# Taking three or four key tiles of each of three heads off TensorE in the last layer of a graph-attention kernel

## The chip, the cores and the metric

One Trainium2 chip, all 8 cores. Each core works on one of the 8 graphs of the batch, with no exchange between cores. The metric is the device time in microseconds of the slowest core.

## What is computed

Four graph layers in a row, each followed by a residual sum and a layer norm; x is 1024 nodes by 128 features per graph, adj a 1024 x 1024 matrix of 0 and 1. The change is in the last layer alone:

```python
Wh = jnp.einsum('bnf,hfd->bhnd', x, W)          # 4 heads of 32
ei = jnp.einsum('bhnd,hd->bhn', Wh, a1)
ej = jnp.einsum('bhnd,hd->bhn', Wh, a2)
e = ei[:, :, :, None] + ej[:, :, None, :]
e = jnp.where(e > 0, e, ALPHA * e)              # ALPHA = 0.2
e = jnp.where(adj[None, None] > 0, e, MASK_VAL)
att = jax.nn.softmax(e, axis=-1)
h = jnp.einsum('bhij,bhjd->bhid', att, Wh)
return jax.nn.elu(h)
```

## The kernel before, in words

All engines run one instruction stream each, in the order written down by hand, and meet through semaphores. In the last layer (`heads(3)` on each engine) the scores lie transposed, keys in the 128 partitions and queries along the free axis. A unit s is one key tile j = s % 8 (128 keys) for one half c of the queries (512) of head n = s // 16; so a head has 16 units, 8 key tiles for half 0 and then 8 for half 1, and the layer has 64.

For a unit the argument of the exponential is mask minus the query's shift plus the leaky relu of query term plus key term, written so that one maximum or one relu does the leaky part. TensorE (`scores(s)`) adds the mask tile by a bf16 product with an identity (`add_mask`, line 1211) and minus the shift row by a product with `sel` (line 1226), into one of RING = 4 banks of PSUM. In the units that `by_act` names, ScalarE has put the relu of the query terms in the bank before (`relu`, line 800) and takes the exponential from PSUM (`exps`, line 813). In the others, the ones in the table SETTLED, VectorE forms the argument from the query terms `si8`, a column of the key terms and the bank (`settle`, line 1743), and ScalarE takes the exponential from the result. The probabilities go to 16 slots in SBUF, and TensorE weighs the values with them, two units at a time, five units behind (`weigh_pair`, line 1257). When a half is through, VectorE copies the sums (`half_done`, line 1760, in step tt = 13 of its own head for half 0 and tt = 5 of the next head for half 1), TensorE turns them back (`turn_back`, line 1268) and VectorE divides (`half_scaled`, lines 1770 to 1772).

Between its units VectorE also finds the shift of the next head: eight maxima over 1024 neighbours (`take_max`, line 1434, query terms plus mask, from SBUF), placed by the table MAX_NEXT at steps tt = 0, 2, 3, 5, 8, 9, 10, 12 of heads 1 and 2, and `find_shift` (lines 1450 and 1451) for half 0 at tt = 5 and half 1 at tt = 12 (9 and 13 in head 0). SyncE's queue then places the shift as a row: `place_shift` issues four small DMAs for each half (line 483), the halves one after the other, and after them it loads the query terms of the next head into all partitions (`load_rows`, line 477, 512 KB) and once the terms for the maxima of head 3 (`load_keys`, line 471). The rows come from a DRAM tensor `row_d`, which the same queue wrote at line 467. GpSimd prepares the masks early (lines 572 and 575), restores the diagonal of `mask_t` (line 587), makes eight small products at the end of head 0 (line 592) and then has nothing but two additions near the end (line 597).

The loop on VectorE:

```python
for s in range(total + lag + 1):
    if s < total and not by_act(layer, s):
        settle(s)
    ...
    if s < total and n + 1 < units:
        if tt in MAX_NEXT[n]:
            take_max(layer, MAX_NEXT[n][tt], n + 1)
        if tt in FIND_NEXT[n]:
            find_shift(layer, n + 1, FIND_NEXT[n][tt])
    e = s - lag - 1
    if e >= 0 and e % BLOCKS == BLOCKS - 1:
        half_done(e)
```

Of the kernel before, what the change touches and what calls it, by code (L numbers as in the profile page):

```python
# [99 lines left out]
def build(nc, t):  # L100
    with ExitStack() as ctx:
# [106 lines left out]

        shmx = sb("shmx", [P, 4])
# [5 lines left out]
        nshift = sb("nshift", [P, 2, BLOCKS])  # L215
# [8 lines left out]
        s_split = sem("s_split")  # L224
# [14 lines left out]
        s_at_again = sem("s_at_again")  # L239
# [70 lines left out]
        s_keys = [sem(f"s_keys{n}") for n in range(H)]  # L310
        s_si8 = [sem(f"s_si8{n}") for n in range(H)]
        s_place = [[sem(f"s_place{n}{c}") for c in range(2)] for n in range(H)]
# [78 lines left out]

        def by_act(layer, s):
            return s % TILES not in SETTLED[layer][s // TILES]
# [4 lines left out]
        def settled(layer, s):  # L398
            return s + 1 - bent(layer, s)
# [4 lines left out]
        def need_bank(eng, layer, s):  # L404

            e = s - RING
            if e >= 0 and by_act(layer, e):
                eng.wait_ge(s_exp[layer], e + 1)
            elif e >= 0:
                eng.wait_ge(s_settle[layer], settled(layer, e))  # L410
# [37 lines left out]
        def _(sp):  # L448
# [24 lines left out]
            def load_rows(n):  # L473

                need(sp, s_score[3], TILES * (n - 1))
                sp.wait_ge(s_stored[1], 16 * 2)
                sp.dma_start(si8[3][n], row_d[1, n:n + 1, :].to_broadcast([P, NODES])).then_inc(s_si8[n], 16)

            def place_shift(n, c):

                sp.wait_ge(s_shift[3], 2 * n + c + 1)
                for it in blocks(c):
# [25 lines left out]
        def _(pool):  # L508
# [57 lines left out]
            for j in range(BLOCKS):  # L566
                if j == RELOAD_AT:
                    pool.wait_ge(s_clip, 2 * QUADS)
                    for k in range(BLOCKS):
                        pool.dma_start(mask_t[:, k, :], t["adj_t"][k * P:(k + 1) * P, :]).then_inc(s_at_again, 16)  # L570
# [22 lines left out]
            pool.wait_ge(s_spare, BLOCKS)  # L593
            for c in range(2):
# [5 lines left out]
        def _(act):  # L600
# [189 lines left out]
            def heads(layer):  # L790
                total = TILES * HEADS[layer]

                def relu(s):
# [6 lines left out]
                    act.activation(ps[:, s % RING, :], si8[layer][n][:, cut(c)], ACT.Relu,  # L800
                                   bias=cols[layer][:, n, 3, j:j + 1]).then_inc(s_relu[layer], 1)

                def exps(s):
                    n, j, r = s // TILES, s % BLOCKS, s % DEEP
                    if by_act(layer, s):
                        act.wait_ge(s_score[layer], s + 1)
                        src, bias = ps[:, s % RING, :], cols[layer][:, n, 4, j:j + 1]
# [54 lines left out]
        def _(pe):  # L862
# [329 lines left out]
            def heads(layer):  # L1192
                wide = F // HEADS[layer] + 1
# [19 lines left out]
                def scores(s):  # L1213
                    n, tt = s // TILES, s % TILES
                    c, j, r = tt // BLOCKS, tt % BLOCKS, s % RING
# [22 lines left out]
                def weigh(s):  # L1238
# [5 lines left out]
                    for it in range(IB):  # L1244
                        acc = ps[:, 6 - 2 * c + it // 2, it % 2 * wide:(it % 2 + 1) * wide]
# [4 lines left out]
                def weigh_pair(s):  # L1250
# [4 lines left out]
                    pe.wait_ge(s_exp[3], s + 2)  # L1255
# [24 lines left out]
                for s in range(total + lag):  # L1280
                    if s < total:
# [49 lines left out]
        def _(dve):  # L1331
# [106 lines left out]
            def find_shift(layer, n, c):  # L1438
# [12 lines left out]
                dve.scalar_tensor_tensor(nshift[:, n % 2, at], best, SLOPE, shift[:, at], ALU.mult, ALU.max  # L1451
# [270 lines left out]
            def heads(layer):  # L1722
# [10 lines left out]
                def settle(s):  # L1733
# [3 lines left out]
                    elif s % TILES < RING:  # L1737
                        dve.wait_ge(s_si8[n], 16)
                    dve.wait_ge(s_score[layer], s + 1)
# [144 lines left out]
```

## Time and profile before

| What | us |
|---|---|
| median of 3 runs (338.6 to 340.09) | 338.82 |
| the profiled execution, its own time | 338.75 |
| its span, slowest core (the others 333.2 to 336.4) | 337.0 |
| TensorE busy (share of the span) | 276.4 (82%) |
| VectorE busy | 264.4 (78%) |
| ScalarE busy | 215.3 (64%) |
| GpSimd busy | 126.3 (37%) |
| line 1743, settle, 128x512, mean of one (25 on the loaded query terms) | 0.744 |
| line 813, exponential 128x512 from PSUM, mean of one (42) | 0.677 |

The span is the time on the core from its first to its last instruction; the remaining 1.75 us of the execution lie around it. Times inside the trace are microseconds from the start of that span. Busy time is an engine's work without waits. An instruction's own duration is often a little longer than the distance to the next one's start, because one begins while the other drains; where work follows work, the distance between starts is the cost.

### The profile page before, as it was taken

How to read it: one execution, taken by the hardware profiler on the slowest of the kernel's cores; microseconds unless marked ns; L12 is line 12 of the kernel's file. 1: busy time of each engine (PE TensorE's matmuls, PEld its weight loads, DVE VectorE, ACT ScalarE, POOL GpSimd, SP SyncE). 2: the span in 40 equal slices, each digit the busy share in tenths (PEclk: the TensorE clock that was granted, in tenths of full speed). 3: DMA queues.
4: the chain of work that ended last, by engine and by line, in shares of the span. 5: the costliest groups of instructions: out<-in, count | busy, mean ns of one | idle time of the engine just before them, and what ended most of it. 6: DMA issues, size and time to landing. Idle time of an engine off the chain costs nothing.

```text
span 337.0 us, 5901 instructions; the slowest of 8 cores (333.2 to 337.0 us)
## 1 busy us (share of the span) xinstructions
PE 276.4 (82%) x2063; PEld 148.3 (44%) x2063; DVE 264.4 (78%) x627; ACT 215.3 (64%) x354; POOL 126.3 (37%) x130
## 2 busy tenths in 40 slices
PE   3889999677298899997997799974988989899950
PEld 2432333114135677775765459942422333233320
DVE  3689999976978989999886481789359878886664
ACT  2478999573147878876853177541766787778623
POOL 2743564545699999998100010100006400001100
PEclk9979999799679999999999589998779999999995
DMA  5684564002407920000000000000070401000002
GB/s 115 82 141 103 81 92 65 0 2 61 127 0 93 196 58 2 3 2 0 2 2 3 0 0 3 0 1 6 12 179 1 125 2 45 19 2 0 1 0 62
DMA packets 12530, 14.23 MB, mean 42 GB/s; under 512 B 4979, under 2 KB 7539, under 8 KB 12502
## 3 DMA queue, kind: packets, MB, share of 16 engines
q0 software_dynamic: 3840, 7.08, 13.9%
q1 hardware_dynamic: 8230, 6.58, 7.6%
q8 instruction: 16, 0.26, 0.3%
q10 hardware_dynamic: 432, 0.21, 0.3%
q14 instruction: 12, 0.10, 0.2%
HBM read 17.19 MB, written 0.59 MB: 53 GB/s over the span
## 4 chain that ended last, share of the span: by engine, by line
PE 43%; DVE 18%; issue 11%; ACT 5%; DVEq 0%; ACTq 0%
PE ps L1115 7%; PE ps L1257 5%; PE ps L1105 4%; PE ps L1125 4%; PE ps L1246 4%; PE ps L1211 4%; PE ps L1226 3%; DVE vf L1434 3%; DVE arena L1640 2%; PE ps L962 2%; PE ps L1268 2%; DVE bns L1459 2%; DVE mask_n L1743 2%; PE ps L983 1%; ACT ps L800 1%
## 5 line engine op out<-in xcount | busy, mean ns | idle before, releaser
L813 ACT ACTIVATE arena<-mask_n,cols 128x512 f32<-128x512 f32 x38 | 27.3, 724 | 26.4 <-DVE mask_n L1743 26.3
L782 ACT ACTIVATE arena<-arena,shmx 128x1024 f32<-128x1024 f32 x32 | 36.8, 1150 | 5.9 <-DVE shmx L1640 5.0
L1640 DVE CUSTOM_DVE_ANT_0 arena<-ps,mask_n 128x1024 f32<-128x1024 f32 x32 | 38.9, 1216 | 0.2
L1562 DVE SCALAR_TENSOR_TENSOR arena<-ps,mask_t 128x1024 f32<-128x1024 f32 x32 | 37.5, 1214 | 1.4 <-PE ps L1002 1.2
L1211 PE MATMUL ps<-mask_t,ident_b 128*128 128x512 bf16 x80 | 31.7, 396 | 7.9 <-ACT ps L800 7.9
L715 ACT ACTIVATE arena<-arena 128x1024 f32<-128x1024 f32 x32 | 32.6, 1049 | 3.5 <-DVE arena L1562 3.1
L1257 PE MATMUL ps<-arena,v 128*33 128x512 f32 x128 | 34.2, 617 | 0.0
L1115 PE MATMUL ps<-ident,arena 128*128 128x128 f32 x256 | 33.7, 274 | 0.3 <-ACT arena L753 0.3
L1434 DVE CUSTOM_DVE_ANT_0 vf<-qs,adj_n 128x1024 bf16<-128x1024 f32 x24 | 29.1, 1224 | 4.1 <-DMA qs<-row_d 3.0
L1115 PEld LDWEIGHTS ps<-ident,arena 128*128 128x128 f32 x256 | 29.2, 140 | 5.8 <-issue 2.1
L572 POOL TENSOR_SCALAR adj_n<-adj_n 128x1024 bf16<-128x1024 bf16 x8 | 29.4, 3671 | 3.6 <-DVE mask_n L1581 3.0
L575 POOL TENSOR_SCALAR mask_t<-mask_t 128x1024 bf16<-128x1024 bf16 x8 | 29.0, 3627 | 0.6
L813 ACT ACTIVATE arena<-ps,cols 128x512 f32<-128x512 f32 x42 | 28.2, 677 | 0.2 <-PE ps L1226 0.2
L1226 PE MATMUL ps<-rowst,sel 128*128 128x512 f32 x48 | 27.6, 602 | 0.0
L1105 PE MATMUL ps<-ks,qs 96*128 96x512 f32 x64 | 23.9, 456 | 4.1 <-DVE shmx L1640 3.7
L1743 DVE SCALAR_TENSOR_TENSOR mask_n<-ks,cols,ps 128x512 f32<-128x512 f32 x25 | 18.3, 744 | 10.5 <-PE ps L1226 7.0
L549 POOL TENSOR_TENSOR cT<-cT,arena 128x512 f32<-128x512 f32 x13 | 16.7, 1281 | 25.7 <-DVE arena L1576 25.7
L1647 DVE COPY arena<-ps 128x512 f32<-128x512 f32 x32 | 22.0, 688 | 5.0 <-PE ps L1115 4.8
L1211 PEld LDWEIGHTS ps<-mask_t,ident_b 128*128 128x128 bf16 x80 | 8.3, 104 | 39.3 <-issue 16.0
L592 POOL TENSOR_SCALAR arena<-vtot,alone 128x128 f32<-128x128 f32 x8 | 8.8, 1114 | 41.2 <-ACT vtot L680 41.2
L753 ACT ACTIVATE arena<-ps 128x512 f32<-128x512 f32 x32 | 19.1, 597 | 7.9 <-PE ps L1115 7.6
L597 POOL TENSOR_TENSOR cT<-cT,arena 128x384 f32<-128x384 f32 x2 | 2.0, 1004 | 49.4 <-DVEq L1776 49.4
(183 smaller groups left out, 574.4 us busy)
## 6 DMA issues: line engine op xcount, KB each, us to landing
mask_t<-in_adj_t POOLq DMA_DIRECT2D x16, 256.0 KB, 9.0
adj_n<-in_adj_n POOLq DMA_DIRECT2D x8, 256.0 KB, 4.7
qs<-row_d SPq DMA_DIRECT2D x3, 512.0 KB, 6.4
ks<-row_d SPq DMA_DIRECT2D x3, 512.0 KB, 4.3
ks<-flat SPq DMA_DIRECT2D x12, 64.0 KB, 2.9
qs<-flat POOLq DMA_DIRECT2D x12, 64.0 KB, 2.7
qs<-flat SPq DMA_DIRECT2D x12, 64.0 KB, 5.6
x<-in_x SPq DMA_DIRECT2D x2, 256.0 KB, 5.6
```

What stands on the lines that cost most here:

```text
L572: pool.tensor_scalar(adj_n[:, j, :], adj_n[:, j, :], 0.0, -BIG, ALU.is_le, ALU.mult).then_inc(s_mask3, 1)
L715: act.activation(prob0[:, n % 3, 2 * g:2 * g + 2, :], arg0[:, (2 * n + g) % 3, :, :], ACT.Exp, scale=2.0 * CLIP).then_inc(s_exp0, 1)
L782: act.activation(prob1[:, n % RING1, :], prob1[:, n % RING1, :], ACT.Exp, scale=-1.0, bias=shmx[:, n % 4:n % 4 + 1], accum_out=den[:, n:n ...
L813: act.activation(prob[:, r, :], src, ACT.Exp, bias=bias).then_inc(s_exp[layer], 1)
L1105: mm = pe.matmul(ps[:, 2 * (n % 2) + k, :], qs[0:3 * D, h, i * P:(i + 1) * P], ks[0:3 * D, h, cut(k)], start=True, stop=True)
L1115: mm = pe.transpose(ps[:, 4 + k, m * P:(m + 1) * P], prob1[:, n % RING1, j * P:(j + 1) * P], ident[:, :])
L1211: pe.matmul(bank, ident_b[:, :], mask_t[:, j, cut(c)], start=opens, stop=False, skip_group_check=True)
L1226: pe.matmul(ps[:, r, :], sel[:, :], rows_of[layer][n][:, cut(c)], start=False, stop=True, skip_group_check=True).then_inc(s_score[layer], 1)
L1257: pe.matmul(ps[ODD * k:ODD * k + W3, 6 + c, :], v3[:, n, j + k, :], prob[:, (s + k) % DEEP, :], start=j == 0, stop=j == BLOCKS - 2, skip_g ...
L1434: dve.tensor_tensor_reduce(junk[:, maxima[layer][0] % 2, 0:terms.shape[1]], terms, mask, 1.0, LOWEST, ALU.add, ALU.max, accum_out=to).then ...
L1562: dve.scalar_tensor_tensor(arg0[:, (2 * n + g) % 3, :, :], ps[:, at:at + 2, :], -0.5, mask_t[:, j, cut(c)].unsqueeze(1).to_broadcast([P, 2 ...
L1640: dve.tensor_tensor_reduce(prob1[:, n % RING1, :], pf[:, 2 * (n % 2) * HALF:(2 * (n % 2) + 2) * HALF], mask_n[:, i, :], 1.0, -LEAST, ALU.a ...
```

## The change

A table WIDE names three or four key tiles of heads 1 to 3. Their units, for both halves of the queries, get no bank, no mask and no row on TensorE and no relu on ScalarE. Instead SyncE writes the placed shift row of a head to DRAM and reads it back into all partitions (`spread_shift`), GpSimd subtracts it from the mask of a tile over all 1024 queries (`mask_less_shift`, two buffers), VectorE adds the leaky part in one operation (`settle_wide`, in the step before the tile's first unit) and ScalarE takes one exponential for both halves. The four banks go round among the units that are left. The table SETTLED is cut at the same time, and GpSimd waits for the reloaded mask tile by tile. The diff, its counting of semaphores left out:

```diff
-THIRD = (1, 4, 6, 9, 12, 15)
-SETTLED = {2: (EVEN,), 3: ((7, 9, 11, 13, 15), THIRD, THIRD, (0, 1, 3, 4, 6, 7, 9, 10, 11, 12, 13, 14, 15))}
+WIDE = {1: (5, 6, 7), 2: (4, 6, 7), 3: (3, 5, 6, 7)}
+SETTLED = {2: (EVEN,), 3: ((7, 9, 11, 13, 15), (14,), (14,), (1, 4, 9, 12))}
...
+        shift_d = nc.dram_tensor("shift_d", (H, NODES), F32, kind="Internal").ap()
+        lowered = k0[:, :, :].bitcast(F32)
+        minus = [vf[1][:, :, :].rearrange("p t f -> p (t f)"), v2[:, :, :].rearrange("p t f -> p (t f)")[:, 0:NODES]]
...
+        def wide(layer, s):
+            return layer == 3 and s % BLOCKS in WIDE.get(s // TILES, ())
...
-            return s % TILES not in SETTLED[layer][s // TILES]
+            return s % TILES not in SETTLED[layer][s // TILES] and not wide(layer, s)
...
+        scored = {layer: [s for s in range(TILES * HEADS[layer]) if not wide(layer, s)] for layer in (2, 3)}
+        wides = [s for s in range(TILES * HEADS[3]) if wide(3, s) and s % TILES < BLOCKS]
...
+        def bank_at(layer, s):
+            return place_of(layer, s) % RING
+
+        def exped(layer, s):
+            s = s - BLOCKS if wide(layer, s) and s % TILES >= BLOCKS else s
+            return sum(not (wide(layer, e) and e % TILES >= BLOCKS) for e in range(s + 1))
...
             def place_shift(n, c):
 
                 sp.wait_ge(s_shift[3], 2 * n + c + 1)
+                if n >= 2:
+                    sp.wait_ge(s_score[3], place_of(3, TILES * (n - 1) - 1) + 1)
                 for it in blocks(c):
                     sp.dma_start(rows_of[3][n][0:1, it * P:(it + 1) * P].bitcast(F32),
                                  nshift[:, n % 2, it:it + 1]).then_inc(s_place[n][c], 16)
+
+            def spread_shift(n):
+
+                for c in range(2):
+                    sp.wait_ge(s_place[n][c], 16 * IB)
+                sp.dma_start(shift_d[n:n + 1, :], rows_of[3][n][0:1, :].bitcast(F32)).then_inc(s_kept, 16)
+                sp.wait_ge(s_kept, 16 * n)
+                need(sp, s_minus, sum(e < TILES * (n - 1) for e in wides))
+                sp.dma_start(lowered[:, n % 2, :], shift_d[n:n + 1, :].to_broadcast([P, NODES])).then_inc(s_lowered[n], 16)
...
             for n in range(1, H):
                 for c in range(2):
                     place_shift(n, c)
+                spread_shift(n)
                 if n + 1 < H:
                     load_rows(n + 1)
...
-            pool.wait_ge(s_at_again, 16 * BLOCKS)
             for j in range(BLOCKS):
+                pool.wait_ge(s_at[j], 16 * 2)
...
+            def mask_less_shift(k):
+                n, j = wides[k] // TILES, wides[k] % BLOCKS
+                pool.wait_ge(s_lowered[n], 16)
+
+                need(pool, s_wide, k - 1)
+                pool.tensor_tensor(minus[k % 2], mask_t[:, j, :], lowered[:, n % 2, :], ALU.subtract).then_inc(s_minus, 1)
+
+            pool.wait_ge(s_unlooped, BLOCKS)
+            pool.wait_ge(s_av[2], TILES)
+            for k in range(len(wides)):
+                mask_less_shift(k)
...
+                    if wide(layer, s):
+                        k = wides.index(s)
+                        act.wait_ge(s_wide, k + 1)
+                        need(act, s_av[layer], s + BLOCKS - DEEP + 1)
+                        act.activation(prob[:, r:r + BLOCKS + 1:BLOCKS, :],
+                                       first_si8[:, k % 2, :].rearrange("p (c n) -> p c n", n=HALF), ACT.Exp,
+                                       bias=cols[layer][:, n, 1, j:j + 1]).then_inc(s_exp[layer], 1)
+                        return
...
-                    exps(s)
-                    r = s - 1 + RING
-                    if r < total and by_act(layer, r):
-                        relu(r)
+                    if not wide(layer, s) or s in wides:
+                        exps(s)
+                    if not wide(layer, s):
+                        at = place_of(layer, s) - 1 + RING
+                        if at < len(scored[layer]) and by_act(layer, scored[layer][at]):
+                            relu(scored[layer][at])
...
-                    pe.wait_ge(s_exp[3], s + 2)
+                    pe.wait_ge(s_exp[3], max(exped(3, s), exped(3, s + 1)))
...
-                    if s < total:
+                    if s < total and not wide(layer, s):
...
+                def settle_wide(k):
+                    n, j = wides[k] // TILES, wides[k] % BLOCKS
+                    dve.wait_ge(s_si8[n], 16)
+                    dve.wait_ge(s_minus, k + 1)
+                    if k == 0:
+
+                        dve.wait_ge(s_relu[3], bent(3, TILES - 1))
+                    elif k >= 2:
+                        dve.wait_ge(s_exp[3], exped(3, wides[k - 2]))
+                    dve.scalar_tensor_tensor(first_si8[:, k % 2, :], si8[3][n], cols[3][:, n, 2, j:j + 1], minus[k % 2],
+                                             ALU.max, ALU.add).then_inc(s_wide, 1)
...
-                    if s < total and not by_act(layer, s):
+                    if s < total and not by_act(layer, s) and not wide(layer, s):
                         settle(s)
+                    if layer == 3 and s + 1 in wides:
+                        settle_wide(wides.index(s + 1))
```

## Rows read from the trace of the kernel before

**Rows 1.** Busy time by engine from first score to first score of heads 1, 2, 3.
```profile
261.90:282.20 20.30, 18.29 (x81) 6.32 (x82) 17.17 (x36) 16.06 (x27) 3.01 (x4) 1.00 0.20 53
282.20:301.70 19.50, 18.14 (x81) 6.32 (x82) 15.87 (x33) 15.33 (x26) 0.00 (x0) 1.00 0.11 28
301.70:320.70 19.00, 19.00 (x86) 6.41 (x85) 13.19 (x25) 13.27 (x22) 2.01 (x2) 1.00 0.02 1
```

**Rows 2.** Timeline of TensorE in head 2 (start, duration, engine, line).
```profile
297.09 0.39 PE L1211 MATMUL ps<-mask_t,ident_b 128*128 128x512 bf16 x1
...
298.11 1.05 PE L1257 MATMUL ps<-arena,v 128*33 128x512 f32 x4
```

**Rows 3.** Timeline of VectorE at units 17 to 20 of the layer.
```profile
265.73 0.16 DVE L1770 TENSOR_SCALAR rden<-ps 128x4 f32<-128x4 f32 x1
...
266.68 1.23 DVE L1434 CUSTOM_DVE_ANT_0 vf<-qs,adj_n 128x1024 bf16<-128x1024 f32 x1 [0.25 <-DVE cT L1772]
...
267.83 1.22 DVE L1434 CUSTOM_DVE_ANT_0 vf<-qs,adj_n 128x1024 bf16<-128x1024 f32 x1
...
268.98 0.75 DVE L1743 SCALAR_TENSOR_TENSOR mask_n<-ks,cols,ps 128x512 f32<-128x512 f32 x1
...
269.63 1.22 DVE L1434 CUSTOM_DVE_ANT_0 vf<-qs,adj_n 128x1024 bf16<-128x1024 f32 x1
```

**Rows 4.** Timeline of the shifts of heads 1 to 3, placing, last matmuls; landing.
```profile
261.84 0.16 DVE L1451 SCALAR_TENSOR_TENSOR nshift<-top,shift 128x4 f32<-128x4 f32 x1
262.04 2.36 SPq L483 DMA_DIRECT2D qs<-nshift  x4
...
281.51 0.16 DVE L1451 SCALAR_TENSOR_TENSOR nshift<-top,shift 128x4 f32<-128x4 f32 x1
...
282.31 0.74 DVE L1743 SCALAR_TENSOR_TENSOR mask_n<-ks,cols,ps 128x512 f32<-128x512 f32 x1
...
301.78 0.16 DVE L1451 SCALAR_TENSOR_TENSOR nshift<-top,shift 128x4 f32<-128x4 f32 x1
...
321.69 1.91 PE L1257 MATMUL ps<-arena,v 128*33 128x512 f32 x8
...
DMA to landing us min/median/max: 1.9/2.0/2.1
```

**Rows 5.** Row to DRAM, and landing of 512 KB: three at once, two, alone.
```profile
240.34 0.73 SPq L467 DMA_DIRECT2D row_d<-arena  x2
...
241.93 0.35 SPq L471 DMA_DIRECT2D qs<-row_d  x1
...
DMA to landing us min/median/max: 6.4/6.4/6.4
...
DMA to landing us min/median/max: 4.3/4.3/4.3
...
DMA to landing us min/median/max: 3.6/3.6/3.6
```

**Rows 6.** GpSimd: group of line 549, then timeline beside VectorE's maxima.
```profile
L549 POOL TENSOR_TENSOR cT<-cT,arena 128x512 f32<-128x512 f32 x13 | 16.7, 1281 | 25.7 <-DVE arena L1576 25.7
...
257.17 0.60 POOL L592 TENSOR_SCALAR arena<-vtot,alone 128x128 f32<-128x128 f32 x1
257.29 1.32 DVE L1434 CUSTOM_DVE_ANT_0 vf<-qs,adj_n 128x1024 bf16<-128x1024 f32 x1
257.75 2.39 POOL L592 TENSOR_SCALAR arena<-vtot,alone 128x128 f32<-128x128 f32 x1
258.54 1.21 DVE L1434 CUSTOM_DVE_ANT_0 vf<-qs,adj_n 128x1024 bf16<-128x1024 f32 x1
```

**Rows 7.** Group of line 715: an exponential of 128x1024 from SBUF.
```profile
L715 ACT ACTIVATE arena<-arena 128x1024 f32<-128x1024 f32 x32 | 32.6, 1049 | 3.5 <-DVE arena L1562 3.1
```

**Rows 8.** Granted clock after a near-idle stretch, and a weighing at half clock.
```profile
234.00:236.00 2.00, 1.59 (x5) 0.36 (x4) 1.86 (x9) 1.30 (x2) 0.00 (x0) 0.50 0.03 8
...
248.69 1.80 PE L1257 MATMUL ps<-arena,v 128*33 128x512 f32 x4
```

More of the change, by code:

```diff
@@ L309, in build @@
         s_qkeys_ps = sem("s_qkeys_ps")
-        s_keys = [sem(f"s_keys{n}") for n in range(H)]
-        s_si8 = [sem(f"s_si8{n}") for n in range(H)]
-        s_place = [[sem(f"s_place{n}{c}") for c in range(2)] for n in range(H)]
+        s_kept = sem("s_kept")
+        s_lowered = [None] + [sem(f"s_lowered{n}") for n in range(1, H)]
+        s_minus = sem("s_minus")
+        s_wide = sem("s_wide")
+        s_keys = [None] + [sem(f"s_keys{n}") for n in range(1, H)]
+        s_si8 = [None] + [sem(f"s_si8{n}") for n in range(1, H)]
+        s_place = [None] + [[sem(f"s_place{n}{c}") for c in range(2)] for n in range(1, H)]
         EVENTS = {
@@ L398, in settled @@
         def settled(layer, s):
-            return s + 1 - bent(layer, s)
+            return sum(not wide(layer, e) and not by_act(layer, e) for e in range(s + 1))
         def arg_at(layer, s):
@@ L404, in need_bank @@
         def need_bank(eng, layer, s):
[L406 to L409, printed above, removed]
+            at = place_of(layer, s) - RING
+            if at < 0:
+                return
+            e = scored[layer][at]
+            if by_act(layer, e):
+                eng.wait_ge(s_exp[layer], exped(layer, e))
+            else:
                 eng.wait_ge(s_settle[layer], settled(layer, e))
@@ L481, in place_shift @@
                 sp.wait_ge(s_shift[3], 2 * n + c + 1)
+                if n >= 2:
+                    sp.wait_ge(s_score[3], place_of(3, TILES * (n - 1) - 1) + 1)
                 for it in blocks(c):
@@ L799, in relu @@
                     need_bank(act, layer, s)
-                    act.activation(ps[:, s % RING, :], si8[layer][n][:, cut(c)], ACT.Relu,
+                    act.activation(ps[:, bank_at(layer, s), :], si8[layer][n][:, cut(c)], ACT.Relu,
                                    bias=cols[layer][:, n, 3, j:j + 1]).then_inc(s_relu[layer], 1)
@@ L1192, in heads @@
             def heads(layer):
-                wide = F // HEADS[layer] + 1
+                width = F // HEADS[layer] + 1
                 total, lag = TILES * HEADS[layer], LAGS[layer]
@@ L1214, in scores @@
                     n, tt = s // TILES, s % TILES
-                    c, j, r = tt // BLOCKS, tt % BLOCKS, s % RING
+                    c, j, r = tt // BLOCKS, tt % BLOCKS, bank_at(layer, s)
                     if j == 0 and n == 0:
@@ L1736, in settle @@
                         dve.wait_ge(s_ev["si"], ev("si", layer, c))
-                    elif s % TILES < RING:
+                    else:
                         dve.wait_ge(s_si8[n], 16)
-                    dve.wait_ge(s_score[layer], s + 1)
-                    need(dve, s_exp[layer], max((e + 1 for e in range(s) if not by_act(layer, e)
+                    dve.wait_ge(s_score[layer], place_of(layer, s) + 1)
+                    need(dve, s_exp[layer], max((exped(layer, e) for e in scored[layer] if e < s and not by_act(layer, e)
                                                  and settled(layer, e) <= settled(layer, s) - RING), default=0))
                     dve.scalar_tensor_tensor(arg[:, arg_at(layer, s), :], si8[layer][n][:, cut(c)],
-                                             cols[layer][:, n, 2, j:j + 1], ps[:, s % RING, :], ALU.max, ALU.add
+                                             cols[layer][:, n, 2, j:j + 1], ps[:, bank_at(layer, s), :], ALU.max, ALU.add
                                              ).then_inc(s_settle[layer], 1)
+                def settle_wide(k):
[8 more added lines that the diff above has]
+                                             ALU.max, ALU.add).then_inc(s_wide, 1)
                 def half_done(s):
```

19 lines of the change are left out of this document (10 added, 9 removed).

## The prediction, written before the changed kernel had been run

> **What bounds the kernel now.** I read the busy times by head first. Each head is 16 units (one key tile, one query half), and the change touches heads 1 to 3, which take 20.3, 19.5 and 19.0 us of the profiled core [rows 1]. TensorE is busy 18.3, 18.1 and 19.0 of these, VectorE 17.2, 15.9 and 13.2, ScalarE 16.1, 15.3 and 13.3. TensorE is the fullest, VectorE close behind in heads 1 and 2, GpSimd only 3.0, 0 and 2.0. Then the timeline of TensorE in head 2: two scores (mask and row, lines 1211 and 1226) start at 297.09, their weighing of values follows at 298.11 [rows 2], and two weighings in a row take 1.91 at 321.69 [rows 4]. So a unit's score costs TensorE 0.51 us and the weighing of a pair 0.96. Third, the queues are in order and one row of numbers joins the heads: head n+1 needs its shift, which VectorE finishes in step 13 of head 0 and in step 12 of heads 1 and 2. The reader is to see when: I call the ends of line 1451 T1 = 262.0, T2 = 281.7, T3 = 301.9 [rows 4]. The last long run of matmuls starts at 321.69 and ends at 323.6 [rows 4]; what follows it (statistics, output) is not touched.
>
> **What is removed.** Twenty units lose their score: 6, 6 and 8 in heads 1 to 3, so 20 x 0.51 = 10.2 us of TensorE. VectorE had 25 settles in heads 1 to 3 (6, 6 and 13) and keeps four, all in head 3: the 14 still listed for heads 1 and 2 is in a wide tile. Ten wide operations replace them. Each is 128x1024 with two SBUF inputs, like the maxima of line 1434, which follow one another at 1.15 us (266.68, 267.83) [rows 3]; 21 settles at 0.65 (268.98 to 269.63) are 13.7, ten wide ones 11.5. ScalarE turns 20 exponentials into ten of 1024, about 1.05 us each by line 715 [rows 7]. So by busy time all engines gain a little. None of that decides, if the wide tiles come late.
>
> **What is added, as a chain.** The first wide tile of a head needs, one after another: the shift placed in a row (four small DMAs), the row written to DRAM, the row read back into 128 partitions, GpSimd's subtraction, VectorE's wide operation.
> - Placing: SP issues four from 262.04 in 2.36 us, so the last starts 1.8 after T1, and it lands 2.0 later [rows 4]: 3.85 us after T.
> - To DRAM: the two writes of line 467 start at 240.34 over 0.73 us, the second near 240.64, and what waits for them is issued at 241.93 [rows 5]: 1.3 us. The new write has one row of 4 KB.
> - Back, 512 KB: 6.4 us where two others follow within a microsecond, 4.3 with one behind it, 3.6 alone [rows 5]. After the change load_rows(2) and load_keys(3) follow in head 1, load_rows(3) in head 2, nothing in head 3; so I take 6.4, 4.3, 3.6. The bounds for each are 3.6 and 6.4.
> - GpSimd: an addition of 128x512 takes 1.28 us at line 549 [rows 6]; 128x1024 is estimated at 2.5. A bf16 input is taken as no dearer; nothing above 512 is shown.
> Sums from T to the first difference ready: 14.1, 12.0 and 11.3 us.
>
> A rule bears on the write. The trace has 1.3 us from issue to use for a small write to DRAM. The Trainium skill (DMA: Bandwidth & Descriptors, Anatomy of one DMA) gives a DMA a fixed part of about 2.0 us, the receipt of a write to HBM the heaviest share. By that the sum would be 0.7 higher in each head, 2.1 in all; its figure was fitted on GpSimd's DMAs, and I keep 1.3.
>
> **Who waits.** VectorE reaches step 20, where settle_wide(0) stands, at 268.98 (the old settle of unit 20) [rows 3]. The difference is ready at 262.0 + 14.1 = 276.1. Everything behind it on VectorE stands still for 7 us: the maxima of the next head, its shift, and the copy (half_done) for which TensorE's turn_back waits. ScalarE stands at exps(21) likewise. Since the next shift is found behind the wide operations, the wait comes back in every head and nothing catches up: it is a loop.
>
> **GpSimd beside VectorE.** The differences after the first are made while VectorE works. The rows show what that does. A small GpSimd operation (line 592) takes 0.60 us at 257.17, but 2.39 us at 257.75, when VectorE runs two maxima with both inputs in SBUF back to back (257.29 and 258.54, until 259.75); it ends 0.39 after they do [rows 6]. So I take it that GpSimd stands still while VectorE has two SBUF inputs, as maxima and wide operations have. The other bound is that it runs on undisturbed.
>
> **The sum**, from the moment A when a head's first difference is ready (maxima and wide 1.15, difference 2.5; find_shift 0.4, two operations of 0.2 by their starts, and half_done 0.6, which lies with the second of them between 281.51 and 282.31 [rows 4]; half_scaled 0.95, 265.73 to 266.68 [rows 3]):
> - Head 1 (tiles 5, 6, 7): wide 1.15; second difference 3.65; wide 4.8; maximum 5.95; third difference 8.45 (find_shift and half_done beside it); wide 9.6; four maxima, half_scaled, find_shift: 15.55. T2 = 276.1 + 15.6 = 291.7, 10.0 later than now.
> - Head 2 (4, 6, 7) has one more maximum between: wide 1.15; maximum 2.3; difference 4.8; wide 5.95; maximum 7.1; difference 9.6; wide 10.75; the rest 16.7. T3 = 291.7 + 12.0 + 16.7 = 320.4, 18.5 later.
> - Head 3 (3, 5, 6, 7), no maxima: wide 1.15, 4.8, 8.45, 12.1; exponential 13.15; then TensorE weighs five pairs (4.8) and turns back once (1.0 at most, as eight small matmuls): 19.0. The end of matmuls is 320.4 + 11.3 + 19.0 = 350.7 instead of 323.6: 27.1 later.
> TensorE's scores and ScalarE's remaining exponentials of heads 1 and 2 (five, with their relus, behind the last wide one) end near T2 and T3, beside the next head's wait. TensorE's own idle costs clock: in 234 to 236, after a near-idle stretch, the granted clock is 0.50 (1.2 of 2.4 GHz), and the weighing that starts at 248.69 takes 1.80 instead of 1.05 [rows 8]. It counts only behind the last wide tile: none to four such runs, 0 to 3 us; I take 1.
> The earlier waits for mask_t by tile cost or give nothing: it has been loaded when they are reached, well ahead of this layer. Sum: 27.1 + 1.0 on the profiled execution's 338.75 gives 366.8; that execution is within 0.1 of the median, 338.82, so nothing is shifted.
>
> **Rivals.**
> - GpSimd isn't held up by VectorE. Then differences follow at 2.5: T2 = 276.1 + 12.9 = 289.0, T3 = 289.0 + 12.0 + 12.9 = 313.9, end 313.9 + 11.3 + 15.5 = 340.7, 17.1 later: 357 with the clock. With every broadcast at 3.6, 352.4. Against it: the 2.39 us. For it: one disturbed operation of another kind. Chance 0.22.
> - The DMA chain is slower (6.4 in all heads, +4.9; the write at 2.0, +2.1): 374. Chance 0.1.
> - Faster: the chain is hidden. It decides at step 20: the first difference would have to be ready by 269.0, 7.0 after T1, where the shortest rows give 3.85 + 1.3 + 3.6 + 2.5 = 11.3. Then VectorE bounds head 1 (17.2 - 6 x 0.65 + 3 x 1.15 = 16.7), VectorE head 2 (15.4), TensorE head 3 (19.0 - 8 x 0.51 = 14.9): 11.8 us less, 327. Chance 0.04.
> - No difference: the wait is about as long as what the lost scores give back, 339. It would need some 4 us of wait per head instead of 7 and more. Chance 0.03.
>
> **How the numbers follow.** The forecast, 366.8, has 0.61. 352.4 is the shortest sum of rows without hold-up, 374 the slow one; the range 352 to 374 leaves out the last two rivals and some of the slow one. About 0.5% is what a measurement of this kernel can tell from no change: faster 0.04, same 0.03, slower 0.93.
>
> **What would show it.** Right: the wide operations of line settle_wide wait for GpSimd, 7 us before the first of head 1 and as long in heads 2 and 3; shifts about 29 us apart; GpSimd's differences at 2.5 when VectorE is idle and 3.6 or more beside it; TensorE's busy share in heads 1 to 3 near a half. The hold-up step is wrong if all ten differences take 2.5; the chain is wrong if the broadcast lands within 9 us of T; all of it is wrong if VectorE doesn't wait at step 20.

## The result, and the profile after

| | median, us | runs |
|---|---|---|
| before, beside the changed kernel | 338.97 | 4 (338.6 to 340.09) |
| after | 366.53 | 4 (365.69 to 368.05) |

The ratio is 1.081 (95% interval 1.076 to 1.086): 8% slower, against a forecast of 366.8. The profiled execution took 365.69, with a span of 364.0 on its slowest core, core 7. That is 27.0 longer than the 337.0 of before. The total agrees with the forecast; not every term of it does, and the rows show which. A few executions in the experiments below fell in a slower state, in which the cores of one die show a lower clock; medians and ratios leave them out.

The busy times of the whole span after, by engine, from the head of the page:

```profile
PE 274.9 (76%) x2023; PEld 148.5 (41%) x2023; DVE 273.9 (75%) x616; ACT 213.5 (59%) x345; POOL 150.0 (41%) x140
```

TensorE lost 20 scores and its busy time fell by 1.5 us only. It runs at a lower granted clock, as the windows of heads 1, 2 and 3 after show (columns: stretch, length, then busy time and count of PE, PEld, DVE, ACT and POOL, granted clock, DMA share, GB/s):

```profile
264.30:291.40 27.10, 16.03 (x64) 6.12 (x65) 20.60 (x32) 15.99 (x25) 10.13 (x6) 0.75 0.19 59
291.40:319.50 28.10, 17.57 (x72) 6.22 (x68) 19.88 (x32) 15.34 (x23) 7.20 (x3) 0.82 0.13 38
319.50:350.60 31.10, 22.42 (x90) 7.82 (x88) 16.01 (x22) 12.77 (x17) 11.36 (x6) 0.78 0.06 18
```

Against [rows 1] the heads went from about 20 us each to 27.1, 28.1 and 31.1, and no engine is full in any of them: TensorE is busy for 59, 63 and 72%, VectorE for 76, 71 and 51%. So the time is in waits. First the chain. SyncE's row write (line 518) and broadcast (line 521) of each head, from its timeline after:

```profile
268.23 0.24 SPq L518 DMA_DIRECT2D shift_d<-qs  x1
269.51 0.33 SPq L521 DMA_DIRECT2D k<-shift_d  x1
295.32 0.24 SPq L518 DMA_DIRECT2D shift_d<-rowst  x1
296.59 0.33 SPq L521 DMA_DIRECT2D k<-shift_d  x1
323.34 0.24 SPq L518 DMA_DIRECT2D shift_d<-qs  x1
324.62 0.34 SPq L521 DMA_DIRECT2D k<-shift_d  x1
```

Then GpSimd's differences (line 638), the first of each head and two that follow in head 1, from its timeline. The bracket is the idle time ahead of the instruction and what ended it:

```profile
273.55 2.13 POOL L638 TENSOR_TENSOR vf<-mask_t,k 128x1024 f32<-128x1024 bf16 x1 [6.38 <-DMA k<-shift_d]
275.64 2.13 POOL L638 TENSOR_TENSOR v<-mask_t,k 128x1024 f32<-128x1024 bf16 x1
278.99 3.04 POOL L638 TENSOR_TENSOR vf<-mask_t,k 128x1024 f32<-128x1024 bf16 x1 [1.23 <-DVE mask_n L1816]
...
300.56 2.13 POOL L638 TENSOR_TENSOR v<-mask_t,k 128x1024 f32<-128x1024 bf16 x1 [18.52 <-DMA k<-shift_d]
...
328.21 2.13 POOL L638 TENSOR_TENSOR vf<-mask_t,k 128x1024 f32<-128x1024 bf16 x1 [19.23 <-DMA k<-shift_d]
```

And VectorE's shifts (line 1511, the second half's), its first three heavy operations of head 1 (wide operations line 1816, maxima line 1494) and the first wide one of heads 2 and 3:

```profile
264.10 0.16 DVE L1511 SCALAR_TENSOR_TENSOR nshift<-top,shift 128x4 fp32r<-128x4 f32 x1
...
275.78 3.07 DVE L1816 SCALAR_TENSOR_TENSOR mask_n<-ks,cols,vf 128x1024 f32<-128x1024 f32 x1 [5.64 <-issue]
278.77 1.27 DVE L1816 SCALAR_TENSOR_TENSOR mask_n<-ks,cols,v 128x1024 f32<-128x1024 f32 x1
279.96 3.15 DVE L1494 CUSTOM_DVE_ANT_0 vf<-qs,adj_n 128x1024 bf16<-128x1024 f32 x1
...
291.21 0.16 DVE L1511 SCALAR_TENSOR_TENSOR nshift<-top,shift 128x4 fp32r<-128x4 f32 x1
...
302.79 3.07 DVE L1816 SCALAR_TENSOR_TENSOR mask_n<-ks,cols,v 128x1024 f32<-128x1024 f32 x1 [5.22 <-issue]
...
319.29 0.16 DVE L1511 SCALAR_TENSOR_TENSOR nshift<-top,shift 128x4 fp32r<-128x4 f32 x1
...
330.45 3.07 DVE L1816 SCALAR_TENSOR_TENSOR mask_n<-ks,cols,vf 128x1024 f32<-128x1024 f32 x1 [5.21 <-POOL vf L638]
```

Two things are to be seen. VectorE stands idle for 5.2 to 5.6 us ahead of the first wide operation of every head, and the first difference of that head has just ended each time. The three waits add up to 16.1 us. And that first wide operation takes 3.07 us instead of some 1.28, because GpSimd has begun its second difference 0.14 earlier (275.64 against 275.78); it ends at 278.85, 1.1 after GpSimd's. The maximum at 279.96 meets the third difference in the same way and takes 3.15, while that difference itself was held by the wide operation at 278.77 and takes 3.04. Three of the ten differences were held like this (2.98 to 3.05), the other seven took 2.13 or 2.14. So the two engines shut each other out for whole instructions; below this is called the lock.

Read along the forecast's terms (T is the end of the second shift, A the moment when the first difference is ready: 275.68, 302.69, 330.34):

| | forecast | measured |
|---|---|---|
| T1 | 262.0 | 264.26 |
| T to first difference ready, heads 1, 2, 3 | 14.1, 12.0, 11.3 | 11.4, 11.3, 10.9 |
| A to T2 | 15.6 | 15.7 |
| A to T3 | 16.7 | 16.8 |
| A of head 3 to the end of the last weighing, clock included | 20.0 | 20.2 |
| end of the last weighing | 351.7 with the clock | 350.6 |

### The profile page after: what moved, and what is told of

It reads as the page before. It is cut to its first block, busy times and chain, and to the rows that moved or that the text cites. A ratio compares the mean times of both kernels' runs of the same rounds, so it can differ in the third digit from the quotient of the medians.

```text
span 364.0 us, 5816 instructions; the slowest of 8 cores (359.8 to 364.0 us)
## 1 busy us (share of the span) xinstructions
PE 274.9 (76%) x2023; PEld 148.5 (41%) x2023; DVE 273.9 (75%) x616; ACT 213.5 (59%) x345; POOL 150.0 (41%) x140
## 4 chain that ended last, share of the span: by engine, by line
PE 33%; issue 20%; DVE 18%; ACT 3%; POOL 3%; DMA 1%; SPq 0%; DVEq 0%; ACTq 0%; POOLq 0%
PE ps L1175 6%; PE ps L1185 4%; PE ps L1165 4%; PE ps L1306 4%; DVE mask_n L1816 3%; DVE vf L1494 2%; PE ps L1317 2%; DVE arena L1700 2%; PE ps L1022 2%; PE ps L1271 2%; PE ps L1286 2%; POOL vf L638 1%; DVE bns L1519 1%; PE ps L1043 1%; POOL v L638 1%
## 5 line engine op out<-in xcount | busy, mean ns | idle before, releaser
L1317 PE MATMUL ps<-arena,v 128*33 128x512 f32 x128 | 36.6, 669 | 6.6 <-ACT arena L859 6.6
L1494 DVE CUSTOM_DVE_ANT_0 vf<-qs,adj_n 128x1024 bf16<-128x1024 f32 x24 | 30.8, 1305 | 1.4 <-DVE cT L1844 1.0
L871 ACT ACTIVATE arena<-ps,cols 128x512 f32<-128x512 f32 x43 | 29.0, 678 | 3.4 <-PE ps L1286 3.3
L859 ACT ACTIVATE arena<-mask_n,cols 128x1024 f32<-128x1024 f32 x10 | 11.5, 1150 | 31.8 <-DVE mask_n L1816 31.7
L1328 PE MATMUL ps<-fold,arena 97*128 97x33 f32 x64 | 11.1, 326 | 24.7 <-DVE arena L1832 24.7
L1271 PE MATMUL ps<-mask_t,ident_b 128*128 128x512 bf16 x60 | 25.8, 429 | 4.7 <-ACT ps L850 4.7
L587 POOL TENSOR_TENSOR cT<-cT,arena 128x512 f32<-128x512 f32 x13 | 16.7, 1282 | 27.9 <-DVE arena L1636 27.9
L1286 PE MATMUL ps<-rowst,sel 128*128 128x512 f32 x42 | 25.4, 627 | 0.0
L1328 PEld LDWEIGHTS ps<-fold,arena 97*128 97x128 f32 x64 | 10.2, 242 | 32.5 <-DVE arena L1832 30.8
L638 POOL TENSOR_TENSOR vf<-mask_t,k 128x1024 f32<-128x1024 bf16 x5 | 11.6, 2315 | 28.1 <-DMA k<-shift_d 25.6
```

The lines of the kernel that those rows point to most:

```text
L1271: pe.matmul(bank, ident_b[:, :], mask_t[:, j, cut(c)], start=opens, stop=False, skip_group_check=True)
L1286: pe.matmul(ps[:, r, :], sel[:, :], rows_of[layer][n][:, cut(c)], start=False, stop=True, skip_group_check=True).then_inc(s_score[layer], 1)
L1317: pe.matmul(ps[ODD * k:ODD * k + W3, 6 + c, :], v3[:, n, j + k, :], prob[:, (s + k) % DEEP, :], start=j == 0, stop=j == BLOCKS - 2, skip_g ...
L1494: dve.tensor_tensor_reduce(junk[:, maxima[layer][0] % 2, 0:terms.shape[1]], terms, mask, 1.0, LOWEST, ALU.add, ALU.max, accum_out=to).then ...
```

## The experiments

The chain, the lock between GpSimd and VectorE, and the order of VectorE's work were the suspects. All ratios are to the kernel before, run on the same chip (its medians there 339.2 to 339.6), with 95% intervals; "less than after" is the difference of medians.

**1. No chain.** The broadcast reads a row that has been in DRAM all along, so it waits for no shift. The wide tiles then subtract wrong numbers; the amount of work is the same.

```diff
-                sp.dma_start(shift_d[n:n + 1, :], rows_of[3][n][0:1, :].bitcast(F32)).then_inc(s_kept, 16)
-                sp.wait_ge(s_kept, 16 * n)
-                sp.dma_start(lowered[:, n % 2, :], shift_d[n:n + 1, :].to_broadcast([P, NODES])).then_inc(s_lowered[n], 16)
+                sp.dma_start(lowered[:, n % 2, :], row_d[0, n:n + 1, :].to_broadcast([P, NODES])).then_inc(s_lowered[n], 16)
...
+            spread_shift(1)
+            spread_shift(2)
             for n in range(1, H):
+                if n == 3:
+                    spread_shift(3)
                 for c in range(2):
                     place_shift(n, c)
-                spread_shift(n)
```

> The broadcast of the shift into all partitions no longer waits for the shift: it reads another row of DRAM, early (so the ten wide tiles subtract wrong numbers; the amount of work is the same). Theory A, the wait for the chain shift, placing, DRAM, broadcast holds up every head and is the main cost, and GpSimd and VectorE exclude one another on two-input operations: the wait before the first wide tile goes, the hold-ups of some 3 to 5 us a head remain: 334 to 341 us. Rival B, only the chain matters and the two engines don't disturb one another: about 327 us. Rival C, the chain is not what holds the heads up: 360 us or more.

Measured 350.43, ratio 1.032 (1.027 to 1.037), 16.1 less than after. The wait before the first wide operation of heads 1 and 2 is gone and 0.25 us is left in head 3, on every core, so the 16.1 back is as much as the three waits added up to. The expectation of 334 to 341 missed by 9 us all the same: without the chain the kernel is still slower than before. The timelines of GpSimd and VectorE in this run say why:

```profile
266.24 2.15 POOL L637 TENSOR_TENSOR vf<-mask_t,k 128x1024 f32<-128x1024 bf16 x1
268.35 3.12 POOL L637 TENSOR_TENSOR v<-mask_t,k 128x1024 f32<-128x1024 bf16 x1
...
276.92 3.11 POOL L637 TENSOR_TENSOR v<-mask_t,k 128x1024 f32<-128x1024 bf16 x1
```

```profile
266.74 2.73 DVE L1493 CUSTOM_DVE_ANT_0 vf<-qs,adj_n 128x1024 bf16<-128x1024 f32 x1 [0.25 <-DVE cT L1843]
269.40 3.15 DVE L1493 CUSTOM_DVE_ANT_0 vf<-qs,adj_n 128x1024 bf16<-128x1024 f32 x1
...
278.08 1.97 DVE L1509 SCALAR_TENSOR_TENSOR shift<-top,cols 128x4 f32<-128x4 f32 x1
```

Differences and maxima, 2.13 and 1.2 alone, take turns and their times add. Even an operation on four numbers per partition waits until GpSimd is through (1.97 instead of 0.16 to 0.20).

**2. A short subtraction.** GpSimd's work shrinks, the chain stays; 1016 of 1024 columns of each difference are left out.

```diff
-                pool.tensor_tensor(minus[k % 2], mask_t[:, j, :], lowered[:, n % 2, :], ALU.subtract).then_inc(s_minus, 1)
+                pool.tensor_tensor(minus[k % 2][:, 0:8], mask_t[:, j, 0:8], lowered[:, n % 2, 0:8], ALU.subtract).then_inc(s_minus, 1)
```

> GpSimd subtracts 8 columns of each wide tile in place of 1024 (the rest of the tile holds old numbers), all waits stay. Theory A: the first subtraction leaves the path (2.1 us a head) and so do the later ones and the time in which VectorE is held up by them, by the trace 6.4, 6.2 and 10 us in heads 1 to 3: about 344 us. Rival B, only the first subtraction of a head is on the path: about 360 us. Wide operations of 1.15 to 1.3 us all through, none near 3.

Measured 350.37, ratio 1.032 (1.028 to 1.035), 16.2 less than after, about midway between the two numbers expected. VectorE still waits for the chain, though less: its three waits add up to 10.0 to 14.1 us on the eight cores, 15.8 to 18.3 in the changed kernel, because the first difference of a head is a link of the chain. And it is no longer held:

```profile
272.43 1.28 DVE L1816 SCALAR_TENSOR_TENSOR mask_n<-ks,cols,vf 128x1024 f32<-128x1024 f32 x1 [5.52 <-issue]
273.63 1.28 DVE L1816 SCALAR_TENSOR_TENSOR mask_n<-ks,cols,v 128x1024 f32<-128x1024 f32 x1
```

**3. Neither** (both edits together, so that wrong rows are subtracted, in 8 columns).

> Both at once: the broadcast doesn't wait for the shift, and GpSimd subtracts only 8 columns of each wide tile (numbers of the wide tiles are meaningless, TensorE's and VectorE's work is that of the changed kernel). Theory A (the wait for the chain, and GpSimd's operations taking time from VectorE's two-input operations, are the whole loss): all that is left is the gain, 327 to 333 us, faster than before. Rival D (the wide tiles cost by something else too: ScalarE's longer exponentials, banks, the order): 340 us or more.

Measured 334.83, ratio 0.986 (0.981 to 0.990), just above the band of the theory and well below its rival. The two costs add: 366.5 - 16.1 - 16.2 = 334.2, against 334.8 measured. They are the whole loss and more; what is left is a gain of 4.4 us on the slowest core.

The slowest core's time also holds scatter from before the changed part: in this run T1 lies between 260.2 and 266.5 on the eight cores. The stretch from T1 to the end of the last weighing is free of it. In us, over the eight cores of each profiled execution:

| kernel | median | range |
|---|---|---|
| before | 61.6 | 61.6 on all eight |
| after | 87.0 | 86.2 to 88.8 |
| 1, no chain | 72.0 | 69.8 to 74.0 |
| 2, short subtraction | 71.9 | 69.9 to 74.2 |
| 3, neither | 55.0 | 53.8 to 57.1 |

By these, edit 1 gives 15.0 back, edit 2 15.1, both 31.9, and the removed work is worth 6.6, not the 12 that the forecast's fastest rival gave to it. In windows of 10 us from 250 to 320 of experiment 3's profiled core the granted clock is 1.00 throughout, so the lower clock of the changed kernel comes with those two costs and goes with them.

**4. The maxima first.** If VectorE finds the next shift before its first wide operation, the loop is cut.

```diff
-MAX_NEXT = (...,) + ({0: 0, 2: 1, 3: 2, 5: 3, 8: 4, 9: 5, 10: 6, 12: 7},) * 2
-FIND_NEXT = ({9: 0, 13: 1},) + ({5: 0, 12: 1},) * 2
+MAX_NEXT = (...,) + ({0: (0, 1), 1: (2, 3), 2: (4, 5, 6, 7)},) * 2
+FIND_NEXT = ({9: 0, 13: 1},) + ({1: 0, 2: 1},) * 2
```

> All eight maxima of the next head and both halves of its shift are put in the first three steps of heads 1 and 2, ahead of the wide operations. Theory A (the wait comes back in every head because the next shift is found behind the operations that wait): the chain of heads 2 and 3 runs beside the head before; only head 1 still waits in full: 342 to 350 us. Rival, each head pays its latency wherever the maxima stand: 364 to 367 us. The distance between shifts falls from 28 to some 14 us and the wait before the first wide operation of heads 2 and 3 goes.

Measured 353.7, ratio 1.042 (1.039 to 1.045): 12.8 less than after, though 3.7 above the slower end of what was expected. VectorE no longer stands idle ahead of the first wide operation of any head, not even of head 1, where a full wait was expected: by the time that the eight maxima are through, the difference is ready. Head 2's first wide operation follows the shift at once, and head 3's waits 0.24 for ScalarE (timeline of VectorE):

```profile
302.66 0.16 DVE L1511 SCALAR_TENSOR_TENSOR nshift<-top,shift 128x4 fp32r<-128x4 f32 x1
302.86 1.28 DVE L1816 SCALAR_TENSOR_TENSOR mask_n<-ks,cols,v 128x1024 f32<-128x1024 f32 x1
...
319.60 1.29 DVE L1816 SCALAR_TENSOR_TENSOR mask_n<-ks,cols,vf 128x1024 f32<-128x1024 f32 x1 [0.24 <-ACT arena L871]
```

But eight maxima, 9.2 us at 1.15 each, now stand on VectorE ahead of a head's wide operations and settles, and the differences still take the lock. TensorE pays for it. The windows of this run, head 1 (columns as above):

```profile
270.00:278.00 8.00, 1.53 (x6) 0.27 (x6) 7.97 (x9) 1.03 (x2) 4.98 (x2) 0.79 0.61 187
278.00:282.00 4.00, 0.23 (x2) 0.24 (x2) 3.64 (x5) 2.01 (x2) 2.32 (x2) 0.50 0.08 1
282.00:286.00 4.00, 4.00 (x14) 2.36 (x16) 1.82 (x4) 1.77 (x3) 1.11 (x1) 0.50 0.22 90
```

TensorE is busy for 1.8 of 12 us, and then full at the lower of its two clock levels (0.50). How the time splits between maxima, lock and clock was not separated.

**5. The subtraction on VectorE.** GpSimd does none of it.

```diff
-            for k in range(len(wides)):
-                mask_less_shift(k)
...
+                    dve.tensor_tensor(minus[k % 2], mask_t[:, j, :], lowered[:, n % 2, :], ALU.subtract).then_inc(s_minus, 1)
```

> VectorE does the ten subtractions itself, right before each wide operation, and GpSimd none. Theory A (what GpSimd does beside VectorE is not free: its 2.1 us exclude VectorE's two-input operations): ten more operations of 1.15 us on VectorE and still faster, about 355 us. Rival (GpSimd's work runs beside VectorE's and so takes load off it): slower than after, 370 us or more.

Measured 360.26, ratio 1.062 (1.057 to 1.066): 6.3 less than after. The direction is as expected, the size about half. The difference takes 1.22 us on VectorE, where GpSimd takes 2.13 and can hold VectorE for nearly as long. The wait for the chain is still there (5.35 us before the first subtraction of head 1).

**6. Maxima first and the subtraction on VectorE** (edits 4 and 5).

> Maxima first (e3) and subtraction on VectorE (e5) together, the chain as changed. Theory A: head 1 still waits in full, heads 2 and 3 don't, and no operation of GpSimd stands beside VectorE: 345 to 350 us. Rival, the queue of VectorE (eleven two-input operations and three subtractions a head) is full and the two don't add: 353 us or more.

Measured 355.99, ratio 1.049 (1.046 to 1.052): slower than edit 4 alone (353.7, ratio 1.042) and on the side of the rival, that VectorE's queue becomes the bound. The gains of 12.8 and 6.3 do not add: where VectorE no longer waits, more work on its queue delays what stands behind it.

**7. The shift written straight from its columns.** The four placings a half seemed to be the dear part of the chain; here each half goes from the 128x4 columns to DRAM in one DMA, ahead of them.

```diff
-                    sp.wait_ge(s_place[n][c], 16 * IB)
-                sp.dma_start(shift_d[n:n + 1, :], rows_of[3][n][0:1, :].bitcast(F32)).then_inc(s_kept, 16)
+                    sp.wait_ge(s_shift[3], 2 * n + c + 1)
+                    sp.dma_start(shift_d[n, c * HALF:(c + 1) * HALF].rearrange("(t p) -> p t", p=P), nshift[:, n % 2, c * IB:(c + 1) * IB],
+                                 allow_slow_non_contiguous=True).then_inc(s_kept, 16)
```

> The shift of each half goes from its column form to DRAM in one DMA of its own, ahead of the four placings; the row no longer has to be placed and then written out. Theory A, the chain is on the path in all three heads: some 2.5 us less in each, about 359 us. Rival: the chain's links are hidden behind something else and the time stays at 366.

Measured 410.45, ratio 1.209 (1.204 to 1.215): 44 slower than after, the largest miss of the study. The second half's write and the broadcast that waits for it, heads 1 and 3, from SyncE's timeline:

```profile
262.52 0.37 SPq L518 DMA_DIRECT2D shift_d<-nshift  x1
279.36 0.34 SPq L524 DMA_DIRECT2D k<-shift_d  x1
...
304.92 0.38 SPq L518 DMA_DIRECT2D shift_d<-nshift  x1
322.45 0.34 SPq L524 DMA_DIRECT2D k<-shift_d  x1
```

On this core 2 KB as 512 single numbers take 16.8 and 17.5 us to land in DRAM, and the broadcast behind them 6.7 to 7.5. On four of the eight cores the split of head 1 is another, some 8 us for the write (7.7 to 8.5) and 17 for the broadcast. Together they take 23.8 to 25.9 on every core; which transfer waits inside for which is not shown. Four placings of 128 numbers each and one row of 4 KB take 5.25 from the shift to the broadcast in the changed kernel (264.26 to 269.51), and the broadcast lands 3.9 later.

**8. All three** (edits 4, 5 and 7).

> Maxima first, direct write and subtraction on VectorE together; GpSimd does nothing in the layer's heads. Theory A: only head 1's wait is left, and VectorE's queue of maxima, subtractions and wide operations (about 20 us in heads 1 and 2) becomes the bound: 343 to 349 us. Rival, the three gains add up in full (13 + 6 + 7 off 366.5): 340 us.

Measured 372.39, ratio 1.097 (1.093 to 1.102). It missed for the reason that experiment 7 shows: its broadcasts are issued 18.7, 16.9 and 18.0 us after the second half's write.

**9. Head 3 alone.** Heads 1 and 2 as before, head 3 as in the changed kernel.

```diff
+THIRD = (1, 4, 6, 9, 12, 15)
+WIDE = {3: (3, 5, 6, 7)}
+SETTLED = {2: (EVEN,), 3: ((7, 9, 11, 13, 15), THIRD, THIRD, (1, 4, 9, 12))}
```

> The changed kernel with its wide tiles in head 3 alone; heads 1 and 2 as before the change. Theory A: each head pays by itself; from the last shift to the end of the matmuls 31.1 us as in the changed kernel's trace (330.34 less 319.45, and 20.2) in place of 21.7: about 349 us. Rival, the cost comes from the three heads together: below 343 us.

Measured 350.91, ratio 1.034 (1.031 to 1.037), as expected: head 3 costs 11.7 us by itself and the other two the remaining 15.6. Each head pays.

**10. Three tries to keep head 3 only, with its shift found early.** VectorE subtracts in all three, the maxima of head 2 stand in steps 0 to 7. The first writes the columns straight to DRAM (edit 7); the second goes by placings and row write; the third is the second with one wide tile less, so that the first wide one comes later.

```diff
+MAX_NEXT = (..., {k: k for k in range(8)})
+FIND_NEXT = ({9: 0, 13: 1},) + ({5: 0, 12: 1}, {3: 0, 7: 1})
...
-WIDE = {3: (3, 5, 6, 7)}
+WIDE = {3: (5, 6, 7)}
```

> Wide tiles in head 3 alone, where VectorE has no maxima; heads 1 and 2 settle as before the change; the maxima of head 3 stand in the first eight steps of head 2, the shift goes straight to DRAM, VectorE subtracts. Theory A: the chain (some 6 us from shift to broadcast) ends before head 3 begins and TensorE's 4 us of scores there come off in part: 335 to 338 us, at or just below the kernel before. Rival: even one head of wide tiles costs its wait: 343 us or more.

> As e9 (wide tiles in head 3 alone, its maxima in the first eight steps of head 2, VectorE subtracts), but the shift goes the changed kernel's way, placed as a row and written to DRAM as one row of 4 KB. The wait of e9 was its write of single elements to DRAM (some 23 us in its trace). Theory A: the chain takes about 9 us from a shift found some 5 us before head 3 starts, and ends near the first wide operation: 336 to 341 us. Rival, e9 was slow because wide tiles cost in any place: 350 us or more.

> As e10 with three wide tiles (5, 6, 7), the first of them two units later. Theory A: the chain is then hidden, TensorE gives up six scores: 335 to 339 us, and no wait before the first wide operation. Rival: as before the change or slower, 339 us or more, because VectorE's subtractions and the maxima moved forward cost as much as the scores give.

Measured 359.34, ratio 1.058 (1.053 to 1.064); 347.97, ratio 1.025 (1.022 to 1.028); 346.65, ratio 1.021 (1.018 to 1.024). The first missed through the direct write: on its profiled core the broadcast is issued 22.9 us after the write (9.9 to 19.0 on the others). The second came out between the two theories. The last two hide the chain. In the third the broadcast is issued at 303.12 and lands in 3.9, and the first subtraction starts at 312.59 without a wait. They are slower than before all the same; the third falls on the side of its rival. The windows of the third show the two stretches in which TensorE runs at its lower clock level (0.50), one in head 2 and one near the end:

```profile
292.00:296.00 4.00, 2.54 (x8) 0.62 (x8) 4.00 (x7) 2.94 (x6) 0.00 (x0) 0.79 0.06 0
296.00:300.00 4.00, 4.00 (x14) 2.41 (x12) 1.94 (x7) 2.06 (x4) 0.00 (x0) 0.50 0.04 0
...
316.00:320.00 4.00, 1.76 (x9) 1.76 (x10) 3.93 (x5) 1.47 (x2) 0.00 (x0) 0.78 0.01 2
320.00:324.00 4.00, 4.00 (x11) 1.15 (x11) 1.93 (x5) 2.91 (x4) 1.00 (x1) 0.50 0.00 0
```

Its timeline of TensorE has the two waits ahead of them:

```profile
292.81 0.39 PE L1271 MATMUL ps<-mask_t,ident_b 128*128 128x512 bf16 x1 [2.37 <-ACT ps L850]
...
318.24 1.92 PE L1328 MATMUL ps<-fold,arena 97*128 97x33 f32 x8 [3.23 <-DVE arena L1836]
```

In both, VectorE is busy for the whole of the 4 us ahead (4.00 and 3.93) while TensorE is busy for 2.54 and 1.76. First it makes maxima, while ScalarE waits 3.08 us for a settle (its exponential at 291.45) and TensorE for ScalarE; then it makes differences and wide tiles while TensorE waits 3.23 us for `half_done`. TensorE then is full at half the clock; before the change the clock was 1.00 in both places. How the 7.4 us over before split between the two was not separated.

## Why the prediction was right, and where not

**Which work waits, and that it loops: right.** VectorE waits at the first wide operation of each head. The forecast had 7 us; the profiled core has 5.2 to 5.6. On the eight cores head 1 waits 5.5 to 7.7, heads 2 and 3 4.2 to 6.1. Cutting the loop at the chain (experiment 1) or in the order of the maxima (4) gives back 16.1 and 12.8. Experiment 9 shows that head 3 pays by itself.

**The chain's terms.** The placing took 3.97 (forecast 3.85), the row write 1.28 from issue to use (1.3). On this term the Trainium skill (DMA: Bandwidth & Descriptors, Anatomy of one DMA) has about 2.0 us fixed, fitted on DMAs that GpSimd issues. SyncE's row write took 1.28 here, and the measurement decides. The term that was off on the profiled core is the read back, "so I take 6.4, 4.3, 3.6". From the broadcast's issue to GpSimd's start it took 4.04, 3.97 and 3.59 (273.55 - 269.51, 300.56 - 296.59, 328.21 - 324.62). GpSimd's difference was estimated at 2.5 from an addition of half the size and took 2.13. Together the chain came out 2.7, 0.7 and 0.4 shorter.

For head 1 that was partly luck of the core. In the same execution the first broadcast lands after 6.0, 5.6 and 5.7 us on cores 0, 2 and 4, and VectorE waits 7.3 to 7.7 there. Over the eight cores head 1 has 3.8 to 6.0 to landing, head 2 3.8 to 4.2, head 3 3.4 to 3.9. So the ordering of the forecast holds, but one trace of one core doesn't give the size: the 6.4 of [rows 5] is 4.4 to 6.6 on the other cores of before, and 3.8 for the same load on core 7 after.

Two of the forecast's own signs did not come as written. TensorE's busy share was to be near a half in heads 1 to 3; it is 59 to 72%. And the chain was to be wrong if the broadcast landed within 9 us of T. On the profiled core it lands 9.1, 9.1 and 8.7 after T. But the sign was badly placed: the forecast's own terms give 3.85 + 1.3 + 3.6 = 8.75 for head 3.

**GpSimd beside VectorE: the step that was wrong in kind.** The prediction has "GpSimd stands still while VectorE has two SBUF inputs". That is one half. The wide operation at 275.78 and the maximum at 279.96 show the other: VectorE stands still just as well (3.07 and 3.15 us against 1.2 to 1.3) when GpSimd began first. The rival in which GpSimd runs on undisturbed is out by the 3.04 at 278.99; the held differences take 3.0, where the forecast had 3.6 or more. It takes two inputs in SBUF on VectorE's side. A settle, with one of its two inputs in PSUM, started first and held no difference, and a copy of sums from PSUM runs at its usual 0.68 in the middle of one:

```profile
333.44 0.73 DVE L1803 SCALAR_TENSOR_TENSOR mask_n<-ks,cols,ps 128x512 f32<-128x512 f32 x1
333.66 2.14 POOL L638 TENSOR_TENSOR vf<-mask_t,k 128x1024 f32<-128x1024 bf16 x1 [1.23 <-DVE mask_n L1816]
...
337.03 3.05 POOL L638 TENSOR_TENSOR v<-mask_t,k 128x1024 f32<-128x1024 bf16 x1 [1.23 <-DVE mask_n L1816]
338.01 0.68 DVE L1832 COPY arena<-ps 97x512 f32<-97x512 f32 x1
```

The Trainium skill (SBUF — State Buffer, "SBUF: two separate sides") has this as a rule: the port pair that the two share is an exclusive lock, taken for a whole instruction by whichever starts first, with two SBUF inputs on VectorE's side. The trace agrees, by the 3.04 for GpSimd and the 3.07 and 3.15 for VectorE. The sum from A to T2 survived the error, 15.7 against 15.6, since the times of a difference and of a VectorE operation add in either order: the second wide operation was through 4.4 after A (forecast 4.8), the maximum 7.4 (5.95), the third wide one 9.8 (9.6). Experiment 2 prices the differences at 16.2 of the loss, the first of each head as a link of the chain included, and 3 shows that with the chain they make all of it.

**The start and the end.** T1 came 2.3 later than in the trace of before. That is scatter: before, T1 lies between 258.2 and 262.0 on the eight cores (median 260.9), after between 260.2 and 264.3 (median 261.2), and the profiled core is the latest both times. The clock's term held. Behind the last wide operation, which is through at 342.1, one weighing still runs at the lower level, 1.92 instead of 1.05; from 344.96 on the pairs take 0.9 to 1.0 each. In windows of 2 us the granted clock is 0.50 until 344, 0.83 to 346 and 1.00 after that. The forecast had 1 us, and from A to the end 20.2 were measured against 20.0.

```profile
342.31 1.92 PE L1317 MATMUL ps<-arena,v 128*33 128x512 f32 x4
...
344.96 2.77 PE L1317 MATMUL ps<-arena,v 128*33 128x512 f32 x12
347.66 1.08 PE L1328 MATMUL ps<-fold,arena 97*128 97x33 f32 x8
348.67 1.91 PE L1317 MATMUL ps<-arena,v 128*33 128x512 f32 x8
```

That the low clock inside heads 1 and 2 adds next to nothing to the waits held too: A to T2 and A to T3 came out within 0.1 of a sum that gives it nothing.

From T1 to the end of the last weighing the profiled core lost 24.7 us where 28.1 were forecast (86.3 against 61.6 before; the median of the cores lost 25.4). The later T1 gave 2.3 of these 3.4 back. So the small difference that is left, 1.1 us in the profiled execution and 0.3 in the median, is in part two errors that offset each other, and its size is luck.

**What the removed work is worth.** The forecast's fastest rival had 11.8 us, a sum of busy times in which some engine is full in every head. Experiment 3 has 6.6 from T1 on. Why it is about half was not taken apart; the short subtractions and the wide operations remain in it, and its maxima still stand between them.

## What to carry to other kernels

When work goes off the fullest engine, follow the first operand of what replaces it from the moment it exists, and look for a loop: a wait ahead of the work that makes the next round's operand comes back every round (here 5 us or more, three times). GpSimd is not free room beside a VectorE that has two SBUF inputs: their times add, so an elementwise pass that meets such work costs VectorE up to GpSimd's 2.1 us, when VectorE itself needs 1.2. And what is moved forward on an in-order queue to hide a wait delays what served another engine there; here TensorE waited and then ran at its lower clock. Last, a profile is one core of several: compare a stretch on all of them before a term is read from it.

## What the runs showed of the hardware

- The order decides who is held: 3.04 us for GpSimd (2.13 alone), 3.07 and 3.15 for VectorE (1.28 and 1.22 alone), and 1.97 for a VectorE operation on 4 numbers per partition (0.16 to 0.20 alone). A copy with its one input in PSUM was not held (0.68), and a settle with one of two inputs in PSUM held no difference (2.14).
- A write of 512 single numbers (2 KB) from SBUF columns to DRAM held its reader back by 7.7 to 22.9 us, depending on the core, a write of one 4 KB row by 1.28, a placing of 128 single numbers within SBUF by 2.0 [rows 4]. With the direct write the 512 KB read back behind it landed after 6.7 to 17.5 us (experiment 7).
- In the changed kernel the 512 KB read back took 3.8 to 6.0 us to land in head 1, with two other loads of that size issued behind it, 3.8 to 4.2 with one and 3.4 to 3.9 alone, over the eight cores of one execution. Before the change the first of three such loads took 4.4 to 6.6 over the cores, where [rows 5] have 6.4.
